# Routing table and padding rows in the attention stage, and a patch embedding made tile by tile

### Which function is being tuned?

```python
p = x.reshape(B, C, hp, PATCH, wp, PATCH).transpose(0, 2, 4, 1, 3, 5).reshape(B, 36, 768)
h = concat([cls, p @ tok_W + tok_b, txt], axis=1)          # B=16, S=1+36+128=165, D=256
h = h + attention(layernorm(h))                            # 16 heads of 16, rope, causal
x = layernorm(h).reshape(N, D)                             # N = 16*165 = 2640
val, idx = top_k(x @ router_w, 2); gates = softmax(val)    # 8 experts, 2 per token
h1 = gelu(x @ w1[e] + b1[e])                               # D -> 1024
out = normalise(x + h1 @ w2[e] + b2[e]) * gamma[e] + beta[e]
h = h + sum over the token's experts e of gate * out
```

### What does the change do?

In the attention block, TensorE embeds tiles 0 to 2, each over its 6 steps, before the first batch, and tiles 3 and 4 after the first batch's projection. The first three batches take their patch rows from the on-chip buffer, the others from `pe_rows` as before. VectorE makes the low parts of the attention weights after the first batch's statistics, and ScalarE's first expert weight loads come later. The last batch's residual goes into `H` in place of `HR`, without a reload of its rows, and its GpSimd rsqrt stands ahead of the scatters of the batch before.

At the end of the attention block, TensorE sums the expert counts beside the last ranks, the setup constants are loaded in round 16 into the staging buffer (`stage`, which the expert weights have left by then), and VectorE works out ends and table behind its last round. The padding rows are stored from there, by SyncE and ScalarE. The experts block starts with the loads of its tiles; the three parameter tables come in on SyncE's queue behind the second tile, and only GpSimd and (from the third round on) VectorE wait for them. The chain that works out the table is the same one, moved; the diff below has its two ends.

```diff
+Setup = namedtuple("Setup", "ident pad b1s tc ctot cum took tf ntf gap zf zg ge gp ni table ends")
...
+def store_pads(nc, eng, experts, a, pads, ends, done):
+
+    for e in experts:
+        z = eng.value_load(ends[0:1, e:e + 1], min_val=0, max_val=E * REG - TR)
+        eng.dma_start(two_halves(a["slots"][bass.ds(z, TR), :]), pads).then_inc(done, 16)
...
-        stg = sb("stg", [P, 2, FF], F32)
+        stg = a["stage"][:, :].rearrange("p (a f) -> p a f", a=2)
+        v = setup_views(a["stage"])
+        cum, took, tf, ntf, gap = v.cum, v.took, v.tf, v.ntf, v.gap
+        ctot, zf, zg, ge, gp, ni, tc_, table, ends = v.ctot, v.zf, v.zg, v.ge, v.gp, v.ni, v.tc, v.table, v.ends
+        pads = v.pad.rearrange("p (h c) -> p h c", h=2)
...
-        acc = [A7[:, 0:D], AQ[:, 0, 0:D], AQ[:, 1, 0:D], AS[0][:, 0:D], AS[1][:, 0:D]]
+        acc = [bank[:, 0:D] for bank in (A7, AS[0], AS[1], AT[0], AT[1])]
+        EARLY = P // NPATCH
...
+            def load_text(dst, b, landed):
                 sp.dma_start(dst[0:1, 0, :], a["cls"].rearrange("a b d -> (a b) d")).then_inc(landed, 16)
-                sp.dma_start(dst[1:HEAD, 0, :], a["pe_rows"][bass.ds(b * NPATCH, NPATCH), :]).then_inc(landed, 16)
                 sp.dma_start(dst[HEAD:P, 0, :], txt[bass.ds(b * TXT, P - HEAD), :]).then_inc(landed, 16)
                 sp.dma_start(dst[0:TAIL, 1, :], txt[bass.ds(b * TXT + P - HEAD, TAIL), :]).then_inc(landed, 16)
+
+            def load_patches(dst, b, landed):
+
+                if dst is H and b < EARLY:
+                    src = emb[b * NPATCH:(b + 1) * NPATCH, 0, :]
+                else:
+                    src = a["pe_rows"][bass.ds(b * NPATCH, NPATCH), :]
+                sp.dma_start(dst[1:HEAD, 0, :], src).then_inc(landed, 16)
+
+            def load_rows(dst, b, landed):
+                load_patches(dst, b, landed)
+                load_text(dst, b, landed)
+
+            def store_patches(tiles):
+                for t in tiles:
+                    r0, n = tok_tiles[t]
+                    sp.wait_ge(s["emb_ok"], t + 1)
+                    sp.dma_start(a["pe_rows"][r0:r0 + n, :], emb[0:n, t, :]).then_inc(s["pe_out"], 16)
...
-            for t, (r0, n) in enumerate(tok_tiles):
-                sp.wait_ge(s["emb_ok"], t + 1)
-                sp.dma_start(a["pe_rows"][r0:r0 + n, :], emb[0:n, t, :]).then_inc(s["pe_out"], 16)
-            sp.wait_ge(s["pe_out"], 16 * len(tok_tiles))
+                rows = rows_of(b)
+                sp.dma_start(a["out"][bass.ds(b * S, P), :], rows[:, 0, :]).then_inc(s["h2_out"], 16)
+                sp.dma_start(a["out"][bass.ds(b * S + P, TAIL), :], rows[0:TAIL, 1, :]).then_inc(s["h2_out"], 16)
+
+            def load_setup():
+                sp.wait_ge(s["w1lo"], NB)
+                sp.wait_ge(s["w2lo"], NB)
+                for dst, n in ((v.tc, "tile_c"), (v.ident, "ident"), (v.b1s, "b1_t"), (v.pad, "pad")):
+                    sp.dma_start(dst, a[n]).then_inc(s["c_in"], 16)
+
+            def store_first_pad():
+                sp.wait_ge(s["c_in"], 16 * 4)
+                sp.dma_start(two_halves(a["slots"][E * REG:E * REG + TR, :]), pads).then_inc(s["pads"], 16)
+
             sp.wait_ge(s["cleared"], 1)
-            load_rows(H, 0, s["h_in"])
+            load_text(H, 0, s["h_in"])
+            sp.wait_ge(s["emb_ok"], 1)
+            load_patches(H, 0, s["h_in"])
             for third in range(3):
                 sp.dma_start(KA[6:71:64, third, :, 0:S], a["ones_row"]).then_inc(s["rows_in"], 16)
             await_(sp, "xn_ok", 1)
             load_rows(H, 1, s["h_in"])
+            store_patches(range(3))
 
             def one(b, par):
                 if there(b):
                     spread_keys(b)
-                if there(b - 3):
+                if b == NB:
+                    load_setup()
+                if b == NB + 2:
+                    store_first_pad()
+                if there(b - 3) and b - 3 < NB - 1:
                     await_(sp, "x2_ok", b - 3)
                     await_(sp, "h2_out", 32 * (b - 3))
                     load_rows(HR, b - 3, s["hr_in"])
@@ -297,12 +370,19 @@
                     move_maxima(b - 1, 1 - par)
                 if there(b - 3):
                     store_h2(b - 3)
+                if b == 0:
+                    store_patches(range(3, len(tok_tiles)))
+                if b == 1:
+                    sp.wait_ge(s["pe_out"], 16 * len(tok_tiles))
                 if there(b + 2) and there(b):
                     await_(sp, "xn_ok", b + 2)
                     load_rows(H, b + 2, s["h_in"])
 
             rounds(sp, one)
+            sp.wait_ge(s["ends_ok"], 1)
+            store_pads(nc, sp, range(E // 2), a, pads, ends, s["pads"])
             sp.wait_ge(s["h2_out"], 32 * NB)
+            sp.wait_ge(s["pads"], 16 * (E + 1))
...
+                if there(b - 3) and b - 3 == NB - 1:
+                    rsqrt(mv2, rs2, nm2, nb2, "2", b - 3)
                 if there(b - 4):
                     scatter(b - 4, 0)
-                if there(b - 3):
+                if there(b - 3) and b - 3 < NB - 1:
                     rsqrt(mv2, rs2, nm2, nb2, "2", b - 3)
...
 
-            load_w1(0)
-            load_w2(0)
             xn_apply(0)
             x_high(0, 0)
             x_low(0, 0)
+            load_w1(0)
+            load_w2(0)
+            act.wait_ge(s["wcv"], 4)
 
             rounds(act, one)
+            act.wait_ge(s["c_in"], 16 * 4)
+            act.wait_ge(s["ends_ok"], 1)
+            store_pads(nc, act, range(E // 2, E), a, pads, ends, s["pads"])
 
...
-            dve.wait_ge(s["wcv"], 2)
-            nc.vector.scalar_tensor_tensor(out=wq_l[:, :, :], in0=wq32, scalar=WSCALE, in1=wq_h[:, :, :],
-                                           op0=ALU.mult, op1=ALU.subtract).then_inc(s["wcv"], 1)
-            nc.vector.scalar_tensor_tensor(out=wo_l[:, :, :], in0=wo32, scalar=WSCALE, in1=wo_h[:, :, :],
-                                           op0=ALU.mult, op1=ALU.subtract).then_inc(s["wcv"], 1)
+            def embed(tiles):
+                for t in tiles:
+                    n = tok_tiles[t][1]
+                    dve.wait_ge(s["emb_mm"], t + 1)
+                    nc.vector.tensor_tensor(emb[0:n, t, :], acc[t][0:n, :], pb[0:n, :], ALU.add).then_inc(s["emb_ok"], 1)
+
+            def low_weights():
+                dve.wait_ge(s["wcv"], 2)
+                nc.vector.scalar_tensor_tensor(out=wq_l[:, :, :], in0=wq32, scalar=WSCALE, in1=wq_h[:, :, :],
+                                               op0=ALU.mult, op1=ALU.subtract).then_inc(s["wcv"], 1)
+                nc.vector.scalar_tensor_tensor(out=wo_l[:, :, :], in0=wo32, scalar=WSCALE, in1=wo_h[:, :, :],
+                                               op0=ALU.mult, op1=ALU.subtract).then_inc(s["wcv"], 1)
+
             dve.wait_ge(s["tokb_in"], 16)
-            for t, (r0, n) in enumerate(tok_tiles):
-                dve.wait_ge(s["emb_mm"], t + 1)
-                nc.vector.tensor_tensor(emb[0:n, t, :], acc[t][0:n, :], pb[0:n, :], ALU.add).then_inc(s["emb_ok"], 1)
-            dve.wait_ge(s["const_in"], 16 * (len(CONSTS) + 1))
             dve.wait_ge(s["cleared"], 1)
-            dve.wait_ge(s["ready"], 1)
+            embed(range(1))
...
+                rows = rows_of(b)
+                if rows is HR:
+                    dve.wait_ge(s["hr_in"], 64 * b + 64)
+                else:
+                    dve.wait_ge(s["xn_ok"], b + 1)
...
             norm1_stats(0)
+            low_weights()
+            embed(range(1, 3))
+            dve.wait_ge(s["const_in"], 16 * (len(CONSTS) + 1))
...
+                if b == 0:
+                    embed(range(3, len(tok_tiles)))
...
+            link = Chain(dve, s["setup_step"], 0)
+            dve.wait_ge(s["c_in"], 16 * 4)
+            dve.wait_ge(s["cleared_tab"], 1)
+            dve.wait_ge(s["rk_ps"], NB)
+            link(nc.vector.tensor_copy(ctot, AQ[0:1, 0, 0:E]))
+            link(nc.vector.tensor_tensor(zf, ctot, tc_[:, TILES * E:TILES * E + E], ALU.add))
+            nc.vector.tensor_copy(ends, zf).then_inc(s["ends_ok"], 1)
...
+            nc.vector.tensor_copy(table, tf[:, 0:2, :].rearrange("o a t -> o (a t)")).then_inc(s["tab"], 1)
...
+            def embed(tiles):
+                for t in tiles:
+                    r0, n = tok_tiles[t]
+                    for k in range(KP):
+                        if t == 0:
+                            pe.wait_ge(patch_in[k], 16)
+                        ins = mm(acc[t][0:n, :], pt[:, k, r0:r0 + n], pw[:, k, :], start=(k == 0), stop=(k == KP - 1))
+                    ins.then_inc(s["emb_mm"], 1)
+
             pe.wait_ge(s["tokw_in"], 16)
-            for k in range(KP):
-                pe.wait_ge(patch_in[k], 16)
-                for t, (r0, n) in enumerate(tok_tiles):
-                    ins = mm(acc[t][0:n, :], pt[:, k, r0:r0 + n], pw[:, k, :], start=(k == 0), stop=(k == KP - 1))
-                    if k == KP - 1:
```

(148 more changed lines are left out.)

72 lines of the change are left out of this document (18 added, 54 removed).

### What did one profiled run look like?

The page is one execution under the profiler, slowest core; times in us unless marked ns, Lnnn a source line. Parts: engine busy times, 40 slices in busy tenths (PEclk is TensorE's granted clock), DMA queues, the critical chain, the costliest instruction groups (busy, mean ns, idle before and its releaser), DMA issues. The chain is left out here.

```text
span 741.3 us, 20897 instructions
## 1 busy us (share of the span) xinstructions
PE 584.9 (79%) x7128; PEld 464.5 (63%) x7129; DVE 467.2 (63%) x1255; ACT 360.1 (49%) x750; POOL 428.5 (58%) x512
## 2 busy tenths in 40 slices
PE   6347878888888888897661029999999999999990
PEld 4234556566656656665541018989888989888770
DVE  1136778788888888886641304676676676665751
ACT  1023556566666556655421007564565565456650
POOL 5022447788778777867755010565665665666644
PEclk9756999679877998877855559999999999999996
DMA  6322444344444444432111580223322322233211
GB/s 223 101 65 73 125 118 120 99 129 126 122 122 128 129 130 127 128 113 74 42 53 31 134 258 14 45 46 43 58 47 38 57 50 38 38 45 45 38 24 21
DMA packets 77325, 63.29 MB, mean 85 GB/s; under 512 B 39111, under 2 KB 72344, under 8 KB 76856
## 3 DMA queue, kind: packets, MB, share of 16 engines
q1 hardware_dynamic: 49272, 27.26, 14.2%
q0 software_dynamic: 14224, 11.95, 10.6%
q10 hardware_dynamic: 13744, 22.95, 9.7%
HBM read 36.32 MB, written 17.54 MB: 73 GB/s over the span
## 5 line engine op out<-in xcount | busy, mean ns | idle before, releaser
L1115 PE MATMUL HP<-xh,W1H 128*128 128x256 f16 (+1 forms) x464 | 119.9, 260 | 1.2 <-DVE xl L1266 0.8
L1116 PE MATMUL HP<-xl,W1H 128*128 128x256 f16 (+1 forms) x464 | 118.8, 258 | 0.0
L1117 PE MATMUL HP<-xh,W1L 128*128 128x256 f16 (+1 forms) x464 | 118.7, 258 | 0.0
L1130 PE MATMUL OP<-W2H,hh 128*128 x392 | 106.9, 273 | 0.1
L1132 PE MATMUL OP<-W2H,hl 128*128 x392 | 106.9, 273 | 0.0
L1131 PE MATMUL OP<-W2L,hh 128*128 x392 | 106.8, 273 | 0.0
L384 POOL DMA_INDIRECT slots<-XR,slotu x64 | 91.2, 1424 | 23.0 <-issue 20.1
L1355 POOL TENSOR_TENSOR xb<-X,b2s 128x512 f32<-128x512 f32 (+1 forms) x29 | 30.1, 1040 | 127.4 <-DVE r L1285 99.2
L1174 ACT ACTIVATE hf<-HP,b1s 128x256 f32<-128x256 f32 (+1 forms) x232 | 88.4, 431 | 22.6 <-PE HP L1117 22.5
L1277 DVE TENSOR_TENSOR hl<-hf,hh 128x512 f16<-128x512 f32 (+1 forms) x116 | 72.1, 629 | 28.6 <-ACT hh L1184 28.4
L1367 POOL DMA_INDIRECT out<-y,du x49 | 81.1, 1655 | 13.3 <-issue 11.5
(11 more groups left out here) (196 smaller groups left out, 1525.8 us busy)
## 6 DMA issues: line engine op xcount, KB each, us to landing
stg<-in_w ACTq DMA_DIRECT2D x32, 512.0 KB, 6.0
X<-slots SPq DMA_DIRECT2D x20, 258.0 KB, 2.8
KA<-qkhl SPq DMA_DIRECT2D x96, 41.2 KB
QA<-qkhl SPq DMA_DIRECT2D x96, 41.2 KB
out<-HR SPq DMA_DIRECT2D x16, 128.0 KB
W2L<-in_patch_t SPq DMA_DIRECT2D x6, 288.0 KB, 8.5
H<-in_txt SPq DMA_DIRECT2D x16, 91.0 KB
HR<-in_txt SPq DMA_DIRECT2D x16, 91.0 KB
```

The costliest lines, as they stand in the source:

```text
L1115: mm(out, wh, xh[:, par, k, 0:n], start=(k == 0), stop=False)
L1116: mm(out, wh, xl[:, par, k, 0:n], start=False, stop=False)
L1117: ins = mm(out, wl, xh[:, par, k, 0:n], start=False, stop=(k == KD - 1))
L1130: mm(OP[par][:, half, :], hh[:, par, f, rows], wh, start=(f == 0), stop=False)
```

### How fast was the old version?

| | |
|---|---|
| median time | 742.83 us |
| profiled execution | 743.01 us, span 741.3 us |
| busy PE / PEld / DVE / ACT / POOL | 584.9 / 464.5 / 467.2 / 360.1 / 428.5 us |
| 0 to 30 us: PE busy, granted clock, DMA share | 17.36 us, 0.99, 0.61 |
| 30 to 60 us: the same | 13.75 us, 0.56, 0.23 |
| 390 to 412 us: the same | 3.90 us, 0.50, 0.08 |
| 412 to 442 us: the same | 2.44 us, 0.50, 0.81 |
| 442 to 480 us: the same | 38.00 us, 0.95, 0.15 |
| last scatter of the attention block issued | from 403.56 us, for 1.34 us |
| first instruction of the experts block | 411.12 us |
| loads of X from slots, 258 KB each, issue to landing | 2.8 us median of 20 |
| parameters b2, gamma, beta: 1,024 KB each, issue to landing | 10.3, 12.2, 13.8 us |

### What did the forecast say?

The prediction took the kernel to be latency-bound at both places, chains of loads, small operations and stores holding TensorE back: 742.8 - 13 (start) - 19.5 (boundary) = 710.3 us, rounded to 710, range 702 to 719.

### What happened to the run time?

The kernel now needs 3.8% less time.

The kernel after took 714.48 us (median of 4 runs, 713.10 to 720.25) against 743.52 us: ratio 0.9615, 95% interval 0.9549 to 0.9681. A later repeat of the same kernel on another chip gave 719.52 us against 743.33: 0.9682 (0.9659 to 0.9705). Its 719.52 us is just above the predicted range of 702 to 719. The profiled execution took 713.12 us, its span is 711.4 us.

A forecast was written before the change was run, and what follows sets the result against it.

The forecast's parts named there:

- The term for the start: Start of the kernel, up to the first projection: a gain of 14 us, of which 13 us were kept.
- the term for the boundary between the two blocks: Attention block's end to first expert matmul: 22 us gained, 1.5 given back, another 1 off; 19.5 us kept.
- the first batch's statistics: Start: tile 0's rows go straight into H, so the statistics come at 18 us, against 31.73 before.
- The add of embedding tile 0: Start: tile 0 needs only its own six steps, so the last patch loads bring it out near 13 us.
- From statistics to projection: Start, first batch: the 6.8 us between its statistics and its projection stay as before.
- Projection: Start, first batch: projection at 24.5 to 25 us against 38.55 before, a gain of 14 us.
- I keep 13 us: Start: of the 14 us gained at the first projection, 13 us count in the total.
- 1 us for the late embedding tiles: Round 0: tiles 3 and 4, still to be made, may cost the second batch about 1 us at low clock.
- I summed 22 us: Boundary: first expert matmul about 8.5 us after the experts block's start in place of 30.5, 22 us gained.
- 1.5 for a later end of the attention block: Boundary: pad stores sharing DMA engines and the moved rsqrt end the block 1 to 2 us later; 1.5 given back.
- 1 for the third tile: Boundary: the third tile's rows queue behind 3 MB of parameters, for which another 1 us is taken off.
- The first X: Boundary: the load of X takes about 3 to 4 us without the parameter loads, against 7.24 before.

The follow-up runs named there:

- boundary part alone: The kernel after with the start part undone: embedding with the step outermost, all patch rows through device memory; 729.66 us, ratio 0.9778 to the kernel before.
- start part alone: The kernel before plus tile-by-tile embedding, first three batches' patch rows from the on-chip buffer, later low weights and weight loads; experts' setup unmoved; 737.30 us, ratio 0.9873.
- a variant with 261.5 us: The kernel after with ScalarE's loads of the second batch's expert weights held until the first batch's spread queries and keys landed; 718.92 us, ratio 0.9617.

### Why the prediction came true

The forecast was 710 us, 32.5 us less than before, in a range of 702 to 719. Measured were 714.48 us and 29.0 us less, then 719.52 us, just above the range, and 23.8 us less on a second chip. Direction and mechanism hold. The term for the start was too large, and the term for the boundary between the two blocks came out near by luck, since two errors in it cancel.

The main cause: the setup of the experts block (constants, table, pad rows) no longer stands between the last scatter and the first expert matmul. From the block's first instruction to that matmul it was 30.5 us before and is 6.8 after, 23.7 us less, and 7.0 in the kernel with the boundary part alone, which took 16.6 us less than the one before (ratio 0.9778, 0.9734 to 0.9823; 13.2 to 19.8 us, beside a forecast of 19.5). The earlier start alone took off 9.5 us (0.9873, 0.9843 to 0.9902).

- Start: the first batch's statistics were forecast at 18 us and measured at 18.26. The add of embedding tile 0 came at 15.6 and not near 13, since TensorE waited for the patch loads, but its rows were in H 2.2 us behind the add. From statistics to projection I carried over 6.8 us; it was 7.9, mainly because GpSimd's power for the first batch (the first half of its rsqrt) took 2.08 us in place of 0.72. It is now that engine's first operation behind the memsets; before, a small copy into XR stood there and took 1.26 us, and behind the power it takes 0.18. Projection at 26.1 for a forecast 24.5 to 25: gain 12.4 for 14.
- The step that failed: "I keep 13 us". I let the start's gain run through the 16 batches unshortened, but for 1 us for the late embedding tiles. These tiles cost TensorE nothing (they ended at 35.8, the next transpose was due at 37.5). What took from it was another thing, in steps that the profiles show. The first batch's spread queries (its queries, laid out anew by SyncE's transfers) now land while expert weights load, and the first scores start only 9.35 us earlier than before. The first batch's copy, some 60 us on, came 8.1 us earlier (106.52 against 114.64 us), and 9.2 us in the repeat. With the start part alone the kernel was 9.5 us faster (7.3 to 11.7), 3.5 us below my term; there the shift was 10.8 us at the first scores, 9.4 at the first copy and 6.8 at the last one. Holding the weight loads back brought the first scores 3.8 us forward and showed no gain in the time (ratio 0.9617 beside 0.9615 and 0.9682 of the change itself), but a gain of up to a few us would be hidden in these intervals. So that the gain shrinks on its way is shown; which wait in the rounds takes it is not.
- What stays open: the length of those rounds. From the 1st to the 14th copy the same kernel took 252.2 us in one execution and 258.0 in another, both at a granted clock of 0.82, and other variants 257.3 to 261.5 at 0.78 to 0.81. A part is the clock, since a variant with 261.5 us had 7.3 us more TensorE time for the same matmuls. Of the 5.8 us between the two profiles of the same kernel, 2.9 lie where GpSimd once waits between two scatters, 4.75 us in one and 7.29 in the other; the rest is spread, and its cause is open. These 5.8 us are more than the 4.4 us by which the two profiled spans differ (711.4 and 715.8 us); the first batch's way from its projection to its copy gave 2.1 back (80.4 and 78.3 us).
- Boundary: I summed 22 us, less 1.5 for a later end of the attention block, less 1 for the third tile. The 22 were 23.7, so 1.7 us too small, and the 1.5 were too small as well: given back ahead of the block were 3.3 us in the profiled execution and 3.7 to 4.3 in others with the rsqrt moved, in two steps: 1.9 us because the rsqrt ahead of the scatters delays them (put back, the way from residual to last copy shrinks from 13.3 to 11.3 us), and 1.4 to 2.4 us between last copy and block, 14.0 and 14.1 us without pad stores there and 15.5 to 16.5 with them. The queues' last packet came 6.2 to 7.3 us after the start of the last scatter in the six kernels with pad stores there, and about 4.7 us after it in the two without. That it is the pad stores' traffic that delays it was not tried by itself. The third tile's load took 11.0 us behind the 3 MB of parameters, and its transpose came 8.8 us after the first expert matmul in place of 7.2; in the other executions with the boundary part it came after 7.0 to 7.3 us and cost nothing. By the stages that makes 18.6 us in the profiled execution and 19.3 in the repeat; I had 19.5.
- The first X: I put its load at 3 to 4 us with the parameter tables behind it, in place of 7.2, and it took 2.7. With the tables issued first, in the kernel that is otherwise the one after, that load took 10.2 us and the first expert matmul came 13.6 us after the block's start in place of 6.8 to 7.0. That kernel took 723.48 us, 4.6 us more than a variant of the kernel after on the same chip, a difference within the intervals.

With the tables issued first, on ScalarE's queue (q10) and X behind them on SyncE's (q1), the two queues moved packet for packet while both had work. DMA queues of that variant from 417 to 419 us (queue, kind: packets, MB, share of 16 engines):

```profile
q10 hardware_dynamic: 103, 0.71, 85.3%
q1 hardware_dynamic: 102, 0.11, 15.1%
```

103 packets against 102, but 0.71 MB against 0.11: a load with small packets beside one with large ones gets a small part of the bytes. This fits the 10.2 us that the 258 KB of the first X took. The Trainium skill's DMA: Bandwidth & Descriptors, under "Queues, rings and completion order", says that each DMA engine alternates between its queues packet by packet; the trace agrees, with those 103 and 102 in the profile's count of packets.

The last scatter ends on GpSimd at 395.4 us in the kernel after, and the experts block begins at 403.1. The DMA queues from 400 to 401 us (queue, kind: packets, MB, share of 16 engines) show the scatters' last packets (q0) and two packets of SyncE's queue (q1); the last is at 400.3 us, and from 401 on there is none.

```profile
q0 software_dynamic: 14, 0.01, 2.0%
q1 hardware_dynamic: 2, 0.00, 0.4%
```

The Trainium skill's Perfetto Trace Analysis, under "DMA Instruction — SWDGE (GPSIMD)", says that the end of such an instruction in a profile is the end of writing descriptors, not of moving data; the trace agrees, with 4.9 us between the two.

### What carries over to other kernels?

Setup that needs only sums which are ready early belongs behind the last rounds of the stage before, and what is needed first should be loaded first, above all where its packets are small beside those of the rest: here, by the stages of the profiles, that is worth 17 and 7 us of 743. A gain at the head of a long pipeline is not to be booked in full at its end; take the shift at several batches, and profile the same kernel twice before reading differences below one per cent out of its rounds. Moving a small operation ahead of scatters shortens one chain and lengthens the next: see which of the two the following copy waits for. Here it waited for the scatters, and the move lost 2 us ahead of that copy.

### What did the runs show of the hardware?

- One program's attention rounds took 252.2 us and 258.0 us in two executions with the same granted clock (0.82) and, within one, the same number of instructions on each engine; the other stages of the table were within 2 us. One GpSimd wait between two scatters, 4.75 against 7.29 us, sits in the 2.9 us longer of them.
- GpSimd's first operation behind its memsets is slower by over 1 us, whichever it is: the copy into `XR` took 1.24 and 1.26 us there (in two kernels) and 0.18 behind another operation, the power of a 128x2 tile 2.08 to 2.09 there (in six kernels) and 0.70 to 0.73 in the second batch and at the block's end. What it is spent on was not looked for.
- A 258 KB load took 2.7 us from its issue to its first use with nothing in flight ahead of it, 10.2 us when issued 0.7 us after the first MB of another queue, and 11.0 us when issued behind 3 MB on its own queue.
